# Running the first expert stage and the projection of the heads as one program

**Profiler page.** One profiled execution on the slowest core, in us unless ns is written; L12 is line 12 of the kernel. 1 busy time (PEld: TensorE's weight loads), 2 busy tenths in 40 slices (PEclk: granted clock), 3 DMA queues, 4 the chain that ended last, 5 costly groups with the idle time before them and its releaser, 6 DMA issues. The chain is left out here.

```text
span 3071.0 us, 77897 instructions
## 1 busy us (share of the span) xinstructions
PE 2635.5 (86%) x25776; PEld 2026.8 (66%) x25776; DVE 2524.7 (82%) x4228; ACT 1876.2 (61%) x3247; POOL 2164.3 (70%) x1419
## 2 busy tenths in 40 slices
PE   5999999976677777777777777499999999999998
PEld 3777777754455555555555555277777777777776
DVE  5777777768899999999999999377777776777776
ACT  4666666645456666565666656266666666666665
POOL 3666666646799999999999999556666666751256
PEclk9999999988899999999999999789999999999999
DMA  3000000025111111111111111200000000000001
GB/s 115 1 1 0 0 0 0 1 86 133 41 36 36 33 33 32 31 35 31 31 32 33 31 31 28 112 1 1 0 0 0 0 0 1 0 1 1 0 18 38
DMA packets 85574, 77.02 MB, mean 25 GB/s; under 512 B 62832, under 2 KB 71408, under 8 KB 83952
## 3 DMA queue, kind: packets, MB, share of 16 engines
q1 hardware_dynamic: 83360, 71.35, 8.3%
q10 hardware_dynamic: 2128, 4.62, 0.4%
HBM read 50.76 MB, written 25.17 MB: 25 GB/s over the span
## 5 line engine op out<-in xcount | busy, mean ns | idle before, releaser
L1499 POOL TENSOR_TENSOR heads_e<-heads_e,heads_inverse 128x2048 f32<-128x2048 f32 x256 | 1049.1, 4104 | 96.0 <-ACT heads_inverse L1464 92.3
L1472 ACT ACTIVATE heads_e<-heads_score 128x1024 f32<-128x1024 f32 x512 | 511.2, 1024 | 385.2 <-PE heads_score L1369 371.4
L1423 DVE TENSOR_REDUCE heads_top<-heads_score 128x64 fp32r<-128x1024 f32 x512 | 601.9, 1220 | 11.4 <-PE heads_score L1359 11.4
L1430 DVE TENSOR_REDUCE heads_total<-heads_e 128x128 f32<-128x2048 f32 x256 | 583.9, 2281 | 0.0
L709 POOL TENSOR_TENSOR late_h_low<-late_h,late_h_high 128x512 fp32r<-128x512 f32 x256 | 330.2, 1290 | 210.9 <-ACT late_h_high L634 210.4
L1369 PE MATMUL heads_score<-heads_top,heads_minus 128*128 128x512 f32 x1024 | 365.4, 450 | 132.0 <-DVE heads_top L1423 126.1
L709 POOL TENSOR_TENSOR moea_h_low<-moea_h,moea_h_high 128x512 fp32r<-128x512 f32 x256 | 330.3, 1290 | 208.7 <-ACT moea_h_high L634 208.0
L1382 PE MATMUL heads_heads<-heads_e,heads_values 128*32 128x128 f32 x8192 | 290.9, 281 | 114.5 <-ACT heads_heads_out L1454 112.4
L1369 PEld LDWEIGHTS heads_score<-heads_top,heads_minus 128*128 128x128 f32 x1024 | 160.9, 191 | 284.2 <-DVE heads_top L1423 265.1
L1359 PEld LDWEIGHTS heads_score<-heads_queries,heads_keys 128*128 128x128 bf16 x8192 | 266.8, 100 | 112.7 <-issue 75.3
L1359 PE MATMUL heads_score<-heads_queries,heads_keys 128*128 128x64 bf16 x8192 | 304.9, 196 | 32.3 <-DMA heads_queries<-thirds_q 18.4
(11 more groups left out here) (269 smaller groups left out, 6067.8 us busy)
## 6 DMA issues: line engine op xcount, KB each, us to landing
heads_keys<-thirds_k SPq DMA_DIRECT2D x512, 32.0 KB
heads_queries<-thirds_q SPq DMA_DIRECT2D x512, 32.0 KB
thirds_q<-heads_in_thirdsq SPq DMA_DIRECT2D x48, 128.0 KB, 2.3
thirds_k<-heads_in_thirdsk SPq DMA_DIRECT2D x48, 128.0 KB, 2.3
xT<-in_xT SPq DMA_DIRECT2D x16, 256.0 KB, 2.7
x_kept<-xT SPq DMA_DIRECT2D x1, 4096.0 KB, 13.3
heads_kept<-heads_heads_out SPq DMA_DIRECT2D x256, 16.0 KB
heads_out_heads<-heads_kept SPq DMA_DIRECT2D x4, 1024.0 KB, 14.1
```

What stands on the lines that cost most here:

```text
L1423: nc.vector.tensor_reduce(top[half][:, :], score[slot][:, :].rearrange("p (b q) -> p q b", b=BATCH), AX.X, ALU.max).then_inc(top_done, 1)
L1430: nc.vector.tensor_reduce(total[slot % 2][:, :], e[slot][:, :, :, :].rearrange("p a q t -> p q a t"), AX.XY, ALU.add).then_inc(summed, 1)
L1472: nc.scalar.activation(e[c][:, :, half * HALF:(half + 1) * HALF, :], score[slot][:, :].rearrange("p (a t q) -> p a q t", a=BATCH // 2, t=2 ...
L1499: nc.gpsimd.tensor_tensor(e[piece][:, :, :, :], e[piece][:, :, :, :], inverse[piece % 2][:, :].unsqueeze(1).unsqueeze(3).broadcast_to([P, ...
```

**Timings so far.**

| | us |
|---|---|
| median of 3 runs (3072.07 to 3074.44) | 3074.4 |
| the profiled execution | 3072.81 |
| span of its profile | 3071.0 |

**Computes.**

```python
x = x + 0.5 * _L0_ffn_ref(_layernorm(x), ...)    # softmax router, 32 experts of width 64, top 6 of 40
x = x + _L0_attn_ref(_layernorm(x), ...)         # 16 heads of 8; Q, K, V = x @ W.T + b; softmax over axis=1 of hbqk
x = x + 0.5 * _L0_ffn_ref(_layernorm(x), ...)    # the late stages follow: the experts again,
x = x + 0.5 * _L1_ffn_ref(_layernorm(x), ...)    # a dense layer, attention within a sequence,
x = x + _L1_attn_ref(_layernorm(x), ...)         # and the dense layer again
x = x + 0.5 * _L1_ffn_ref(_layernorm(x), ...)
...
def _layernorm(x, axis=-1, eps=1e-05):
    m = jnp.mean(x, axis=axis, keepdims=True)
    v = jnp.var(x, axis=axis, keepdims=True)
    return (x - m) / jnp.sqrt(v + eps)
```

**Change tried.** The two blocks become one, `early_stages`. The projection becomes a class, `Heads`, that uses the banks and norm of the expert stage. The expert stage is now "followed": in its last tiles it already prepares the norm of the first two tiles of the projection. Turned x has two banks (`sh.bank` and `sh.y`), the norm is three tiles ahead, its rows are made by ScalarE (`norm_rows_act`, with two more small operations on GpSimd, `offset`) where VectorE made them. The biased copy of q and k falls away: VectorE takes the rest straight from PSUM. The last downward products come after the first q projection. The save of x to DRAM goes tile by tile. For room, the buffers of h go from 8 to 6 (`H_SLOTS`).

```diff
-        self.rstd = m.sb("rstd", [P, CH], F32)
+        self.rstd = [m.sb(f"rstd{i}", [P, CH], F32) for i in range(2)]
-        self.shift_by = m.sb("shift_by", [P, CH], F32)
+        self.shift_by = [m.sb(f"shift_by{i}", [P, CH], F32) for i in range(2)]
...
+H_SLOTS = (0, 1, 2, 3, 4, 5) + (0, 1, 2, 3, 4) * 2
...
-    HOLD = 8
+    HOLD = 6
...
+class Heads:
...
+        self.product, self.v_bank = (sh.gate, sh.up[0:2]), sh.up[2]
+        self.turned, self.rest = (sh.bank, sh.y), sh.gated[2:4]
...
+    def scalar(self, act):
...
+        def tile(t, parity):
+            first(t, 0, parity)
+            if not beyond(t, 3):
+                copy_in(t + 3)
+            if not beyond(t, 1):
+                wait(act, self.v_done, t)
+                norm.cut_high(act, TILES + t + 1, 1 - parity, sh.route)
+            first(t, 1, parity)
+            if not beyond(t, 2):
+                norm.norm_rows_act(act, TILES + t + 2, parity, self.turned[parity])
+
+        self.before.last_high(act)
+        copy_in(2)
+        over_tiles_far(act, tile)
+
+    def gpsimd(self, pool):
...
+        def tile(t, parity):
+            third(t, 0, parity)
+            third(t, 1, parity)
+            if not beyond(t, 3):
+                deviation(t + 3, 1 - parity)
+
+        def deviation(t, parity):
+            pool.wait_ge(norm.normed, TILES + t - 1)
+            norm.deviation(pool, TILES + t, parity)
+            norm.offset(pool, TILES + t, parity)
...
+    def vector(self, dve):
...
+        def second(t, x, parity):
+            dve.wait_ge(self.first_done[x], t + 1)
+            wait(dve, self.third_done[x], t)
+            nc.vector.scalar_tensor_tensor(
+                self.rest[x][:, :], self.product[x][parity][:, :], k.biases[:, x:x + 1],
+                self.thirds[x][parity][:, 0, :], ALU.add,
+                ALU.subtract).then_inc(self.rest_done[x], 1)
+            dve.wait_ge(self.rest_done[x], t + 1)
+            nc.vector.tensor_copy(self.thirds[x][parity][:, 1, :],
+                                  self.rest[x][:, :]).then_inc(self.second_done[x], 1)
+
+        def tile(t, parity):
+            second(t, 0, parity)
+            if is_first(t):
+                self.before.add(dve, TILES - 1)
+            if not beyond(t, 1):
+                norm.cut_low(dve, TILES + t + 1, 1 - parity)
+            second(t, 1, parity)
+            dve.wait_ge(self.v_done, t + 1)
+            dve.wait_ge(self.x_saved, (t + 1) * 16)
+            dve.wait_ge(norm.x_copied, TILES + t + 1)
+            nc.vector.tensor_tensor(chunks(column(k.xT, t)), chunks(self.v_bank[:, :]),
+                                    k.bv_row[:, :].unsqueeze(1).broadcast_to([P, CH, P]),
+                                    ALU.add).then_inc(self.v_added, 1)
+            if not beyond(t, 3):
+                moments(t + 3, 1 - parity)
+
+        def moments(t, parity):
+            dve.wait_ge(norm.offset_done, TILES + t)
+            norm.moments(dve, TILES + t, self.turned[parity])
+            norm.aggregate(dve, TILES + t)
...
+    def tensor(self, pe):
...
+        def tile(t, parity):
+            pe.wait_ge(norm.n_copied, TILES + t + 1)
+            pe.wait_ge(norm.n_high, TILES + t + 1)
+            pe.wait_ge(norm.n_low, TILES + t + 1)
+            if is_first(t):
+                pe.wait_ge(sh.silu_done, TILES * SLICES)
+            project(t, 0, parity)
+            if is_first(t):
+                for i in range(1, before.LAG):
+                    before.last_down(pe, i)
+                pe.wait_ge(sh.h_done, TILES * SLICES)
+                pe.wait_ge(before.share_copied, TILES)
+            if not beyond(t, 1):
+                norm.turn_back(pe, TILES + t + 1, 1 - parity, sh.route)
+            project(t, 1, parity)
+            wait(pe, self.v_added, t)
...
+            part.then_inc(self.v_done, 1)
+            if not beyond(t, 3):
+                if is_first(t):
+                    pe.wait_ge(sh.y_added, TILES)
+                norm.turn(pe, TILES + t + 3, True, self.turned[1 - parity])
+
+        before.last_down(pe, 0)
+        pe.wait_ge(norm.normed, TILES + 2)
+        norm.turn(pe, TILES + 2, True, self.turned[0])
+        over_tiles_far(pe, tile)
...
-        first_experts(nc, k, "moea_", ins["xT"])
-        head_projection(nc, k, "heads_in_")
+        early_stages(nc, k, "early_", ins["xT"])
```

More of the change, by code:

```diff
@@ L155, in over_tiles, with over_tiles_far @@
     body(TILES - 1, 1)
+def over_tiles_far(eng, body):
+    body(0, 0)
+    body(1, 1)
+    with eng.Fori(1, TILES // 2 - 2) as i:
+        body(i * 2, 0)
+        body(i * 2 + 1, 1)
+    for t in range(TILES - 4, TILES):
+        body(t, t % 2)
 def is_last(t):
@@ L297, in copy_in, with turn @@
                                   ACT.Copy).then_inc(self.x_copied, 1)
-    def turn(self, pe, t, apart=False):
+    def turn(self, pe, t, apart=False, bank=None):
         pe.wait_ge(self.x_copied, t + 1)
-        if self.own_back or apart:
+        if bank is not None:
+            wait(pe, self.normed, t - 1)
+        elif self.own_back or apart:
             wait(pe, self.normed, t)
@@ L304, in turn @@
             self.wait_back(pe, t)
+        bank = self.bank if bank is None else bank
         for c in range(CH):
-            part = self.nc.tensor.transpose(self.bank[:, c * P:(c + 1) * P],
+            part = self.nc.tensor.transpose(bank[:, c * P:(c + 1) * P],
                                             self.xs[:, c * P:(c + 1) * P], self.k.ident[:, :])
@@ L313, in wait_back, with moments @@
         wait(pe, self.n_high, t)
-    def moments(self, dve, t):
+    def moments(self, dve, t, bank=None):
         dve.wait_ge(self.x_turned, t + 1)
         wait(dve, self.aggregated, t)
+        bank = self.bank if bank is None else bank
         for c in range(CH):
-            part = self.nc.vector.bn_stats(self.stats[:, c, :], self.bank[:, c * P:(c + 1) * P])
+            part = self.nc.vector.bn_stats(self.stats[:, c, :], bank[:, c * P:(c + 1) * P])
         part.then_inc(self.stats_done, 1)
@@ L327, in aggregate, with deviation @@
         part.then_inc(self.aggregated, 1)
-    def deviation(self, pool, t):
+    def deviation(self, pool, t, parity):
         pool.wait_ge(self.aggregated, t + 1)
@@ L333, in deviation, with offset @@
         pool.wait_ge(self.var_done, t + 1)
-        self.nc.gpsimd.tensor_tensor(self.rstd[:, :], self.var[:, :], self.k.minus_half[:, :],
+        self.nc.gpsimd.tensor_tensor(self.rstd[parity][:, :], self.var[:, :], self.k.minus_half[:, :],
                                      ALU.pow).then_inc(self.rstd_done, 1)
-    def offset(self, pool, t):
+    def offset(self, pool, t, parity):
         self.nc.gpsimd.tensor_tensor(self.minus_mean[:, :], self.mv[:, :, 0], self.k.minus_one[:, :],
@@ L342, in offset, with norm_rows_act @@
         pool.wait_ge(self.rstd_done, t + 1)
-        self.nc.gpsimd.tensor_tensor(self.shift_by[:, :], self.minus_mean[:, :], self.rstd[:, :],
+        self.nc.gpsimd.tensor_tensor(self.shift_by[parity][:, :], self.minus_mean[:, :],
+                                     self.rstd[parity][:, :],
                                      ALU.mult).then_inc(self.offset_done, 1)
-    def norm_rows_act(self, act, t, parity):
+    def norm_rows_act(self, act, t, parity, bank=None):
         act.wait_ge(self.offset_done, t + 1)
@@ L349, in norm_rows_act @@
         wait(act, self.n_turned, t - 1)
+        bank = self.bank if bank is None else bank
         for c in range(CH):
             part = self.nc.scalar.activation(
-                self.rows[parity][:, c * P:(c + 1) * P], self.bank[:, c * P:(c + 1) * P],
-                ACT.Identity, bias=self.shift_by[:, c:c + 1], scale=self.rstd[:, c:c + 1])
+                self.rows[parity][:, c * P:(c + 1) * P], bank[:, c * P:(c + 1) * P], ACT.Identity,
+                bias=self.shift_by[parity][:, c:c + 1], scale=self.rstd[parity][:, c:c + 1])
         part.then_inc(self.normed, 1)
@@ L361, in norm_rows @@
                 self.rows[parity][:, c * P:(c + 1) * P], self.bank[:, c * P:(c + 1) * P],
-                self.mv[:, c, 0:1], self.rstd[:, c:c + 1], ALU.subtract, ALU.mult)
+                self.mv[:, c, 0:1], self.rstd[parity][:, c:c + 1], ALU.subtract, ALU.mult)
         if CH - 1 in which:
@@ L438, in chain, with logits @@
         self.steps = Chain(dve, self.own, self.LINKS)
-    def logits(self, pe, t):
+    def logits(self, pe, t, parity):
         norm = self.norm
@@ L445, in logits @@
             part = self.nc.tensor.matmul(self.bank[:, c * EXPERTS:(c + 1) * EXPERTS],
-                                         norm.full[0][:, c * P:(c + 1) * P], self.k.wc[:, :],
+                                         norm.full[parity % len(norm.full)][:, c * P:(c + 1) * P], self.k.wc[:, :],
                                          start=True, stop=True)
@@ L552, with distance, __init__ @@
 UP_SLOTS = (0, 1, 2) * 5 + (1,)
-def up_back(u):
```

(191 more changed lines are left out.)

**After the run.** Change in run time: +1.0%.

The kernel became slower: 3104.79 us (median of 4, 3100.72 to 3118.72) against 3074.42 (3072.07 to 3076.8), a ratio of 1.0104 with a 95% interval of 1.0076 to 1.0133. I had forecast 3047.

A forecast was written before the change was run, and what follows sets the result against it. The prediction took VectorE to bound the projection (37.0 to 37.2 us busy of 40). About 15 us from the seam and 12 to 13 from the loop, together about 27 us, gave 3047 us, range 3037 to 3058.

The forecast's parts named there:

- the seam: Between last downward product and first q projection, 16.4 us with TensorE nearly idle: nearly all hidden, gain about 15 us.
- the loop of the projection: Projection's tile loop, bounded by VectorE: about 5.3 us a tile instead of some 6.2, gaining 12 to 13 us over 14 tiles.
- the way to the other side: Projection loop falls into a waiting order, TensorE at lower clock: 7.5 us a tile, about 3078 us; slower by over 0.2%: 0.04.
- my estimate of 4.85: VectorE's need per projection tile, about 4.85 us, once the rows (1.37 us a tile) are taken from it.
- Six buffers of h for eight: Expert stage: fewer buffers should cost nothing; the downward product freeing one precedes the upward one that waits for it.
- rows by ScalarE: Projection loop: ScalarE takes on 1.5 us a tile, replacing two biased copies of about the same sum; stays near 4.7.

**Why the prediction was wrong.**

**The main cause.** The kernel lost 30.4 us though the two stages that the change rewrites gained 23.3. The loss is 54.7 us in the batch attention, which the diff does not touch. The change made TensorE's code ahead of the attention 98 instructions longer. TensorE's attention loop of 1705 instructions thereby lay differently in the blocks of about 256 in which instructions are fetched, and TensorE fetched it again in many of its 20 passes: 107 instruction packets in 800 to 1900 us against 11, and 11 stops of some 4.2 us at the start of a pass (46.4 us in all). With the lower clock behind the stop such a pass took about 5 us longer than the others. This is shown from both sides. The old kernel with 98 idle instructions more on TensorE took 3126.47 us against 3075.71, with 123 packets against 42. The changed kernel with 158 idle instructions more, so that the loop is moved by 98 + 158 = 256 in all, took 3045.66 us with 43 packets. With 60 more it took 3121.4, so it is not any shift that helps. The old kernel moved by 256 kept its attention at 1173.1 us (1173.4 before).

**Where the prediction failed.** It summed only the seam (the gap between the last downward product and the first q projection) and the loop of the projection, and put the rest of the program at nothing without a reason. That step was wrong: the batch attention took 54.7 us more, from the place of its code. Its sentence on the way to the other side looked for the loss inside the projection too (a bad waiting order at the lower granted clock, 7.5 us a tile), and that did not happen: a tile took 5.44. Nothing in the rows of before forecast the loss, but two facts could have raised its chance: the few packets of the instruction queue (42 for some 10,800 instructions, with a loop that runs 20 times) showed that the loop stayed loaded, and the diff plainly changes the code ahead of it.

**The seam.** I said that about 15 of the 16.4 us between the last downward product and the first q projection come back. The first q projection came 13.8 us earlier (650.57 against 664.39), and 15.1 earlier in the changed kernel moved by 158. Right in mechanism and size.

**The loop of the projection.** I said 5.3 us a tile for about 6.2, with VectorE needing 4.85. From the first store of a q part to the last, 15 tiles apart, a tile took 5.44 us (656.12 to 737.65) against 6.08 (671.34 to 762.47). Over 15 tiles that is 9.6 us where I forecast 12 to 13: the term was mis-sized by little, and one cause is visible. The cast of k's second part takes 1027 ns, where that of q takes 428 and both took 427 before. In the stretch from 682 to 687 us this cast runs beside a subtraction of GpSimd, which the new order puts there:

```profile
684.18 1.16 POOL L1150 TENSOR_TENSOR early_heads_thirdsq<-early_gated,early_heads_thirdsq 128x512 bf16<-128x512 f32 x1
...
684.59 1.04 DVE L1179 CAST early_heads_thirdsk<-early_gated 128x512 bf16<-128x512 f32 x1
```

The cast ends 0.29 us after GpSimd's operation does, and 0.60 us a tile over my estimate of 4.85 gives 5.45. No run took the overlap away, but the same trace has casts with and without it: of the 16 casts of k's second part the 14 beside such a subtraction took 820 to 1221 ns, and the two without one (at 658.04 and 733.98 us) took 426 and 427. The Trainium skill, "SBUF — State Buffer", section "SBUF: two separate sides", says that the pair of ports that VectorE and GpSimd share is an exclusive lock; the casts of k fit that. That the lock is the reason is not shown: casts of q ran beside a GpSimd operation on 128x4 (L349) and stayed at 426 to 428.

**Six buffers of h for eight, rows by ScalarE, the save by tiles.** I put no cost on any of them. With the loop of the attention back in its place, the seam gave 15.1 us of 15, and what the projection's loop lacks is about what the slow cast costs (0.60 us a tile). So no large cost of these three is left to find, but none was tried alone. That this kernel, at 3045.66 us, came so near to the 3047 of the forecast is in part luck: the loop gave some 3 us less than forecast, and the stages behind the attention took 2.2 us less, for a reason that is open.

**What stays open.** The place of the loop decides, but which blocks stay loaded is not measured. Nine packets in a refetching pass would fit a loop on 8 blocks and one more fetched ahead, with room for fewer than nine; this is only argued. Nor is it known why some passes fetch again and others do not: in the changed kernel 11 of the 19 passes after a jump back did, and with 60 instructions more all 19. This may be what spreads the times of the changed kernel over 18 us.

**What to carry to other kernels.**

When a change alters the length of an engine's code, look at the instruction queue's packets and at "issue" waits at the start of the passes of every later loop, above all of the largest one, before you judge the change by its total time. A loop of 1705 instructions was here fully reused at one place in the code and fetched again at another 98 instructions on, and the difference, some 50 us, was twice what the rewritten stages gained. If a loss sits in a stage that the diff doesn't touch, move the code with instructions that do nothing. By the right number they tell a real loss from one of place and can also undo it: here 158 did, and 60 made it worse. The number that worked made the whole move 98 + 158 = 256, one block.

**What the runs showed of the hardware that I had not expected.**

- The place of a loop in TensorE's code cost the attention 4 to 6%: it took 1173 to 1175 us in the three kernels with the loop at its old place or 256 instructions on, and 1218 to 1247 in the three with it 98 or 158 (98 + 60) on, with the same instructions. A pass that fetches nine packets stops for 2.9 to 4.3 us in the mean and takes some 4 to 5 us longer.
- Whether a pass fetches again is not fixed: in the changed kernel some passes fetched nine packets and others none.
- A VectorE cast of 128x512 took 426 to 429 ns without, and 820 to 1221 beside, a GpSimd subtraction of 128x512.
- A wait of TensorE that is already past is not free: an instruction of two took 0.11 us, and 254 of them made TensorE's work begin 7.4 us later.
